# Attention scores in four 32-row bands of TensorE, in fp32, for a two-layer transformer block

### What is the reference?

```python
# layer 0, S=512, D=256, 16 heads of 16; bias is (16, 512, 512) per batch entry
x = ln(src) * (1 + scale) + shift              # scale, shift from the timestep
q, k, v = heads(x @ Wq + bq), heads(x @ Wk + bk), heads(x @ Wv + bv)
scores = q / sqrt(16) @ k.T + attention_bias   # fp32
scores = where(mask, -inf, scores)
x = x + softmax(scores) @ v @ Wo + bo
x = x + gelu2(ln(x) * g2 + beta2) @ W1 ... @ W2
# layer 1: the same without bias, with a causal mask, exact gelu, and a gate on the whole layer
```

### Which lines change?

Layer 0 and layer 1 now use the same scheme: queries and keys stay fp32, a chunk of 128 rows is four bands of 32 rows, each band holds two heads, and the queries are kept twice, with the other head's rows multiplied by zero. The four heads of a group go to four bands and four PSUM banks, and the next group waits until all four are drained. The bf16 parts and the twelve copies are gone. ScalarE reorders the layer 0 weights by head. The score banks take PSUM from the feed-forward chain, which has one bank (`psD`) and, where it stands alone, borrows one score bank. The bias ring has 24 buffers. The first ten bias tiles, in a fixed order, are asked for ahead of the branch, the wide constant rows are loaded in three pieces, and the slots of most stages are moved.

```diff
-PARTS = 3
-Q_ROLE = [0, 0, 1, 0, 2, 1]
-K_ROLE = [0, 1, 0, 2, 0, 1]
-BANDS, SHARES = 2, 4
+BANDS, SHARES = 4, 2
+SUBS = SHARES
-RING = 12
-RING1 = 4
-AHEAD = 3
-MASK_AHEAD = 5
+RING = 24
+SCORES_AHEAD = 4.2
+MAX_AHEAD = 3.1
+MAX_STEP = 0.75
+MASK_AHEAD = 7
+FIRST_LOADS = 10
...
-            at(s - AHEAD - (h % 2 if l else 0), "scores", n)
-            at(s - AHEAD + 0.1, "add_max", n)
-            at(s - AHEAD + 1.2, "from_max", n)
+            if j == 0:
+                at(s0 - SCORES_AHEAD, "scores", n // G)
+            at(s0 - MAX_AHEAD + MAX_STEP * j, "add_max", n)
+            at(s0 - MAX_AHEAD + MAX_STEP * j + 0.65, "from_max", n)
...
             for half in range(2):
-                at(s + 13.0 + half, "inner", u, half)
-                at(s + 14.2 + half, "add_inner_bias", u, half)
+                step = 1.0 if alone else 2.0
+                at(s + 12.3 + step * half, "inner", u, half)
+                at(s + 13.4 + step * half, "add_inner_bias", u, half)
...
-        psS = ps("psS", [P, 2, S])
+        psS = ps("psS", [P, G, S])
         psE = ps("psE", [P, 2, S])
-        psC = ps("psC", [P, S])
         psM = ps("psM", [P, S])
-        psD = ps("psD", [P, 2, S])
+        psD = ps("psD", [P, S])
...
-                    if i == BEFORE_ROLES - 1:
-                        for c in range(C):
-
-                            for cut_off, roles in zip((high0, middle0, parts0), ROLES_BY_PART):
-                                sp.wait_ge(cut_off, 2 * c + 2)
-                                for r in roles:
-                                    pair = part0_row[:, c, Q_ROLE[r]:PARTS + K_ROLE[r] + 1:PARTS + K_ROLE[r] - Q_ROLE[r], :]
-                                    sp.dma_start(qk6[r:ROWS:ROLES, c * H // C:(c + 1) * H // C, :, :], pair).then_inc(roles0[c], 16)
...
+            act.wait_ge(qk_in[0], 16)
+            for c2 in range(C):
+                for x in range(2):
+                    act.activation(wqk[0][:, :, x, c2 * P:(c2 + 1) * P].rearrange("p c (h d) -> p c h d", h=H // C),
+                                   by_dim[:, :, x, c2 * P:(c2 + 1) * P].rearrange("p c (d h) -> p c h d", h=H // C), ACT.Copy).then_inc(by_head, 1)
...
+                def keep_q0(c):
+                    wait_bank(act, plan, "Q", c)
+                    act.wait_ge(bq_split[0], SUBS)
+                    for sub in range(SUBS):
+                        ins = act.activation(queries[0][:, sub, c, :], bank_of(plan, "Q", c), ACT.Identity, scale=freq_sides[:, 1 + sub:2 + sub],
+                                             bias=bq_sub[0][:, sub, c:c + 1])
+                    ins.then_inc(drained_a, 1)
...
-                def scores(n):
-                    l, t, h = plan.steps[n]
-                    if l == 0 and h % (H // C) == 0:
-                        pe.wait_ge(roles0[h * C // H], N_ROLES)
-                    if l == 1 and h == 0:
+                def scores(g):
+                    l, t, h = plan.steps[G * g]
+                    c, sub = h // (H // C), h // G % SUBS
+                    if l == 0:
+                        wait_emptied(pe, plan, "Q", c)
+                        wait_emptied(pe, plan, "K", c)
+                    elif h == 0:
 
                         wait_emptied(pe, plan, "project_qk", t)
-                    if n >= 2:
-                        pe.wait_ge(s_drained, n - 1)
-                    w = plan.keys(n) * P
-                    if l == 0:
-                        q, k = qk6[:, h, 0, t * P:(t + 1) * P], qk6[:, h, 1, 0:w]
-                    else:
-                        c, share, band = h // (H // C), h // BANDS % SHARES, h % BANDS
-                        at, i = band * BAND_ROWS, plan.queries.index(t)
-                        q, k = queries1[at:at + BAND_ROWS, share, c, i * P:(i + 1) * P], keys1[at:at + BAND_ROWS, c, 0:w]
-                    pe.matmul(psS[:, n % 2, 0:w], q, k, start=True, stop=True).then_inc(s_filled, 1)
+                    if g:
+                        pe.wait_ge(s_drained, G * g)
+                    if plan.lent[g] is not None:
+                        wait_emptied(pe, plan, *plan.banks[plan.lent[g]][:-2])
+                    w, i = plan.keys(G * g) * P, t if l == 0 else plan.queries.index(t)
+                    for j in range(G):
+                        at = j * BAND_ROWS
+                        pe.matmul(psS[:, j, 0:w], queries[l][at:at + BAND_ROWS, sub, c, i * P:(i + 1) * P], keys[l][at:at + BAND_ROWS, c, 0:w],
+                                  start=True, stop=True).then_inc(s_filled, 1)
```

More of the change, by code:

```diff
@@ L169, in __init__ @@
             else:
-                at(s + 19.9, "store", t)
+                at(s + 18.1 + step, "store", t)
         self.order = [stage for _, _, stage in sorted(found)]
         empties = {"output": "v", "turn_rows": "a", "inner": "v", "outer": "v", "project_qk": "v", "project_v": "v"}
-        self.banks = [(*key, "a") for key in (("T", 0), ("T", 1))] + [("QK", i, "v") for i in range(2 * C)] + [("V", i, "v") for i in range(2)]
-        for stage in self.order:
[L176 to L179, removed]
@@ L180, in __init__ @@
-        self.bank_no = {key[:-1]: n for n, key in enumerate(self.banks)}
-        self.m_users = [stage for stage in self.order if stage[0] in ("turn_context", "turn_channels")]
+        alone = [u for u in range(len(self.units)) if u == len(self.units) - 1 or self.slot[H * u + H] - self.slot[H * u + H - 1] > H]
+        self.banks = list(START_BANKS)
+        self.scores_before = {}
+        self.lent = {}
+        scored = 0
+        for stage in self.order:
+            if stage[0] == "scores":
+                scored += G
+                self.lent[stage[1]] = next((n for n in range(len(self.banks) - 1, -1, -1) if self.banks[n][-1] == "S3"), None)
+            if stage[0] in empties and (stage[0] != "outer" or stage[2] == 0):
+                key = stage[:2] if stage[0] == "outer" else stage
+                u = stage[1] if stage[0] in ("output", "inner", "outer") else stage[2] if stage[:2] == ("turn_rows", "2") else self.units.index((0, stage[-1]))
+                place = "S3" if u in alone and self.banks[-1][-1] == "D" else "D"
+                self.banks.append((*key, empties[stage[0]], place))
+                self.scores_before[key] = scored
@@ L182, in __init__ @@
+        self.bank_no = {key[:-2]: n for n, key in enumerate(self.banks)}
         self.norms = [stage[1:] for stage in self.order if stage[0] == "inv_std"]
@@ L188, in emptied, with same_bank_before @@
     def emptied(self, n):
-        return sum(key[-1] == self.banks[n][-1] for key in self.banks[:n + 1])
+        return sum(key[-2] == self.banks[n][-2] for key in self.banks[:n + 1])
+    def same_bank_before(self, n):
+        return next((i for i in range(n - 1, -1, -1) if self.banks[i][-1] == self.banks[n][-1]), None)
     def by_vector(self, n):
@@ L200, in two_layers @@
     ramp = np.exp(np.arange(P, dtype=np.float32) * np.float32(-np.log(10000.0) / (P - 1))).astype(np.float32).reshape(P, 1)
-    share_of = np.arange(P) % BAND_ROWS // DH
-    shape_table = nc.inline_tensor(np.concatenate([ramp, *((share_of == i).astype(np.float32).reshape(P, 1) for i in range(SHARES))], axis=1))
+    sub_of = np.arange(P) // DH % SUBS
+    shape_table = nc.inline_tensor(np.concatenate([ramp, *((QSCALE * (sub_of == i)).astype(np.float32).reshape(P, 1) for i in range(SUBS))], axis=1))
     shape_dram = shape_table.ap()
@@ L224, in two_layers @@
         rows = sb("rows", [P, N_ROW])
-        freq_sides = sb("freq_sides", [P, 1 + SHARES])
-        bq_share = sb("bq_share", [P, SHARES, C])
+        freq_sides = sb("freq_sides", [P, 1 + SUBS])
+        bqk0 = sb("bqk0", [P, 2 * C])
+        bq_sub = [sb(f"bq_sub{l}", [P, SUBS, C]) for l in range(2)]
         step_i = sb("step_i", [P, 1], I32)
@@ L241, in two_layers @@
         hT2, hT1 = (sb(n, [P, 2, C, P]) for n in ("hT2", "hT1"))
-        qk6 = sb("qk6", [ROWS, H, 2, S], BF16)
-        keys1 = sb("keys1", [P, C, S])
-        queries1 = sb("queries1", [P, SHARES, C, SPLIT * P])
+        keys = [sb(f"keys{l}", [P, C, S]) for l in range(2)]
+        queries = [sb(f"queries{l}", [P, SUBS, C, n]) for l, n in ((0, S), (1, SPLIT * P))]
         vx = [sb(f"vx{l}", [P, T, VW * H + QW - VW]) for l in range(2)]
@@ L297, in two_layers @@
         v_step, stats_ready, rstd_ready, norm_ready, row_norm = (sem(n) for n in ("v_step", "stats_ready", "rstd_ready", "norm_ready", "row_norm"))
-        high0, middle0, parts0 = sem("high0"), sem("middle0"), sem("parts0")
-        roles0 = [sem(f"roles0_{c}") for c in range(C)]
-        bq_shared = sem("bq_shared")
+        by_head = sem("by_head")
+        bq_split = [sem(f"bq_split{l}") for l in range(2)]
         acted, gated = sem("acted"), sem("gated")
+        rows_shifted = sem("rows_shifted")
         rows_scaled, bo_added, b2_added, x1_set, x1_sub, x1_b2 = (sem(n) for n in (
@@ L306, in two_layers @@
         N_MADE, N_EMBED = 5, 15
-        N_ROLES = 16 * ROLES
```

(125 more changed lines are left out.)

218 lines of the change are left out of this document (114 added, 104 removed).

### What did one profiled run look like?

The page is one execution under the profiler, slowest core; times in us unless marked ns, Lnnn a source line. Parts: engine busy times, 40 slices in busy tenths (PEclk is TensorE's granted clock), DMA queues, the critical chain, the costliest instruction groups (busy, mean ns, idle before and its releaser), DMA issues.

```text
span 230.4 us, 4263 instructions; the slowest of 8 cores (220.3 to 230.4 us)
## 1 busy us (share of the span) xinstructions
PE 189.4 (82%) x1553; PEld 131.6 (57%) x1553; DVE 135.1 (59%) x365; ACT 111.6 (48%) x210; POOL 98.2 (43%) x100
## 2 busy tenths in 40 slices
PE   6699662958988569898998989986779899987994
PEld 2383241536556449677796777964664544654483
DVE  3572993389979995956958569433343435551321
ACT  2204202357787574758667586742121055865040
POOL 2233990344679579919799197400202000000110
PEclk9959998579999999999999999999999958999999
DMA  4999699549999996445545310000000000000000
GB/s 90 254 258 279 227 246 226 126 139 273 314 308 368 304 370 210 140 123 150 147 149 168 91 49 1 3 0 0 3 0 0 0 0 3 0 3 1 0 3 23
DMA packets 15611, 29.07 MB, mean 126 GB/s; under 512 B 1888, under 2 KB 5600, under 8 KB 14944
## 3 DMA queue, kind: packets, MB, share of 16 engines
q1 hardware_dynamic: 15584, 28.73, 43.3%
HBM read 25.45 MB, written 0.13 MB: 111 GB/s over the span
## 4 chain that ended last, share of the span: by engine, by line
PE 53%; DVE 22%; issue 6%; DMA 6%; ACT 6%; POOL 3%; SPq 2%; DVEq 0%; ACTq 0%
PE psE L638 11%; PE psD L712 8%; PE psS L630 8%; PE psD L698 7%; PE psC L657 7%; DVE tiles L875 3%; DMA tiles<-in_bias 3%; DMA res<-in_x 3%; ACT prob L491 2%; PE psD L679 2%; DVE tiles L883 2%; DVE work L830 2%; PE psS L612 2%; ACT tiles L483 2%; SPq L380 2%
## 5 line engine op out<-in xcount | busy, mean ns | idle before, releaser
L417 POOL TENSOR_TENSOR tiles<-tiles,mask_neg 128x512 f32<-128x512 f32 x64 | 77.9, 1245 | 28.9 <-DMA tiles<-in_bias 21.3
L491 ACT ACTIVATE prob<-psE 128x512 f32<-128x512 f32 x80 | 47.7, 597 | 35.4 <-PE psE L638 34.8
L875 DVE CUSTOM_DVE_ANT_0 tiles<-psS,tiles 128x512 f32<-128x512 f32 x64 | 43.5, 686 | 25.2 <-PE psS L630 24.9
L638 PE MATMUL psE<-ident,tiles 128*128 128x128 f32 x256 | 41.1, 285 | 9.1 <-DVE tiles L883 5.6
L483 ACT ACTIVATE tiles<-tiles,rmax 128x512 f32<-128x512 f32 x52 | 37.3, 719 | 17.0 <-DVE rmax L875 16.9
L638 PEld LDWEIGHTS psE<-ident,tiles 128*128 128x128 f32 x256 | 30.6, 146 | 19.4 <-ACT prob L491 8.5
L432 POOL TENSOR_TENSOR rstd<-var_eps,neg_half 128x1 f32<-128x1 f32 x9 | 4.9, 550 | 82.5 <-DVE var_eps L898 82.5
L630 PE MATMUL psS<-qk 96*128 96x512 bf16 x64 | 25.3, 397 | 8.0 <-DVE rmax L875 3.9
L657 PE MATMUL psC<-prob,vx 128*32 128x128 f32 x640 | 21.8, 277 | 2.4 <-ACT prob L491 2.4
L657 PEld LDWEIGHTS psC<-prob,vx 128*32 128x32 f32 x640 | 16.4, 110 | 8.1 <-ACT prob L491 5.3
L712 PE MATMUL psD<-w,work 128*128 128x256 f32 x80 | 18.9, 384 | 1.5 <-DVE work L942 1.5
(11 more groups left out here) (108 smaller groups left out, 236.1 us busy)
## 6 DMA issues: line engine op xcount, KB each, us to landing
tiles<-in_bias SPq DMA_DIRECT2D x64, 256.0 KB, 5.5
w<-in_w SPq DMA_DIRECT2D x4, 1024.0 KB, 10.3
qk<-work SPq DMA_DIRECT2D x12, 256.0 KB, 5.0
rows<-in_rows SPq DMA_DIRECT2D x1, 1024.5 KB, 8.5
wqk<-in_wqk SPq DMA_DIRECT2D x2, 512.0 KB, 9.5
res<-in_x SPq DMA_DIRECT2D x1, 512.0 KB, 6.4
prob<-in_wada SPq DMA_DIRECT2D x1, 512.0 KB, 8.5
wv<-in_wv SPq DMA_DIRECT2D x2, 256.0 KB, 9.1
```

The lines of the kernel that those rows point to most:

```text
L417: pool.tensor_tensor(tiles[:, i % RING, :], tiles[:, i % RING, :], mask_neg[:, t, :], ALU.add).then_inc(masked, 1)
L491: act.activation(prob[:, g % PROBS, j, 0:w, :].rearrange("p k q -> p (k q)"), psE[:, n % 2, 0:w * P], ACT.Exp, scale=-1.0)\
L638: mm = pe.transpose(psE[:, n % 2, k * P:(k + 1) * P], tile[:, k * P:(k + 1) * P], ident[:, :])
L875: dve.tensor_tensor_reduce(tile, psS[:, n % 2, 0:plan.keys(n) * P], other, 1.0, -3e38, ALU.add, ALU.max, rmax[:, n:n + 1]).then_inc(s_drai ...
```

### How long did it take before?

| what | value |
|---|---|
| median of 3 runs | 234.88 us (229.48 to 241.99) |
| the profiled execution | 232.23 us, span of its slowest core 230.4 us |
| spans of the cores | 220.3 to 230.4 us; the odd cores are the longest |
| busy, TensorE / VectorE / ScalarE / GpSimd | 82% / 59% / 48% / 43% of the span |
| chain that ended last, by engine | TensorE 53%, VectorE 22%, issue 6%, DMA 6%, ScalarE 6% |
| moved by DMA | 29.07 MB |

### What was predicted before the run?

The prediction took the kernel, where the change acts first, to wait for a preparation and not for an engine at its peak. Sum: 234.9 us less 20 (start) less 4 (scores) plus 2 (bank waits) = 213 us, range 204 to 224.

### Faster or slower?

Change in run time: +4.6%.

The changed kernel is slower: a median of 244.28 us over ten runs (lowest 240.57) against 231.88 us for the kernel before, run beside it; the ratio is 1.0455, with a 95% interval of 1.0377 to 1.0533. Forecast were 213 us. In some runs the cores of one die have a lower granted clock and take some per cent longer: medians are over all runs, ratios with their intervals over the others alone, and a difference "by the ratios" is that of two such ratios, times 232 us.

What follows compares the result with a forecast made beforehand.

Steps and rivals of the forecast that it cites:

- about 20 us go: Preparation ahead of the heads: the first score leaves PSUM near 28 us instead of 47.91 us, saving about 20 us.
- Four bands in about 1.1 to 1.4 us: Score matmuls on TensorE: if four bands overlap as two do, four heads take about 1.1 to 1.4 us.
- level or a little better in layer 0: Layer 0 scores: four heads in four bands cost no more than before, at 0.38 us of TensorE a head.
- In layer 1 the price of the scores: Layer 1 scores, two heads in 1.06 us before: 0.2 us a head better, 3 to 4 us over sixteen heads.
- The attention stretch keeps its pace: From 105 to 135 us TensorE is busy 27.79 of 30 us, so the stretch was to run as before.
- 2 us given back for the lone bank and the group's wait: Lone feed-forward bank and a whole group's wait for four drained banks: together an estimated 2 us lost.
- bands one after another: Four 32-row bands run serially: 0.65 us more per layer 0 head, 42 us against 20 saved, near 255 us; slower given 0.03.

### Why was the prediction wrong?

The main cause of the slowdown: scores in groups of four take four of the kernel's eight PSUM banks instead of two, and the two are taken from the projection and feed-forward chain (two banks to one) and from the values (which move in with the turned context). A chain matmul that waits for its only bank also holds up the heads behind it in TensorE's queue. A unit on an odd core (from the start of one unit's product with the second feed-forward matrix to that of the next) went from 29.3 to 35.1 us with the clock at full; TensorE's idle time in it from 2.2 to 6.5 us. With a second bank for the chain given back alone, at the price of one score matmul in four, the kernel took 232.53 us instead of 244.28, and its ratio to the kernel before was 1.0001 (0.9944 to 1.0058) instead of 1.0455. With all sharing gone it took 224.84 us over five runs, 0.97 of the kernel before. The converse, the kernel before with one bank for the chain and nothing left out, took 261.38 us against 231.29.

Point by point:

- **The start, "about 20 us go" ahead of the heads: mis-sized, the first step that failed.** The start of the changed kernel was forecast well: near 28 us, and VectorE's first pass over a score began at 29.53 us on the odd core. The start before was misread. The 47.91 us taken for the first score were VectorE's fifth pass over scores, and the first began at 38.42 us. The 7.95 us of DMA that were put down to the copies of bf16 parts were the load of a bias tile, which landed at 44.1 us, after four heads had had their pass. So 8.9 us went and not 20 (11.9 us on an even core, 34.6 to 22.7). With the value projections now between the heads, and with the group's wait there, 2 to 8 us of lead are left at the first unit's product with the second feed-forward matrix.
- **Four bands in about 1.1 to 1.4 us: right.** They take 1.07 us. The Trainium skill, "TensorE: Matmul & The Clock Gate", section "Measured speedup vs the span model", has the span of row-tiled matmuls as that of one plus a few ns for each more; the trace agrees, with 1.05 us for one head and 1.07 us for four.
- **Four heads "level or a little better in layer 0": wrong, by little.** 0.38 us is how long one bf16 score record lasts, but the next matmul began 0.22 us after it: 0.88 us for four heads before, 1.07 after, 3 us more over 16 groups. In layer 1 the price of the scores fell as forecast, from 2.12 to 1.07 us for four heads, 4.2 us over sixteen. The stretch as a whole gave less: from the third unit's product with the second feed-forward matrix to the end, the odd core took 76.8 us before and 75.1 us after.
- **"The attention stretch keeps its pace", with 2 us given back for the lone bank and the group's wait: the step that failed most.** The stretch was judged by busy time (27.79 of 30 us), which says nothing of what a smaller PSUM adds. On an even core four units took 121.0 us instead of 108.2. In the first three of them, at a clock of 0.98 and 1.00, TensorE was busy 72.7 and 72.9 us, and idle 18.7 instead of 6.6. Giving the chain its second bank back cut the three from 91.3 to 82.0 us, a bank for the values to 78.9, and two groups of scores at a time to 77.8, below the 79.4 of the kernel before. The values' place was not in the sum at all. The group's wait cost little there and more at the start: with it removed alone the kernel took 235.75 us, and the odd core came to its first product with the second feed-forward matrix at 82.9 us instead of 88.8.
- **The way to end slower that was named, bands one after another, did not happen.** The kernel ended slower by another way, which the sum had at 2 us.
- The sum also started from 234.9 us, the median of three runs; over ten it is 231.88.

The sum with the measured terms, for an even core (core 0): 12.8 us lost over four units, less 4.0 us of lead at the first of these products, and 2.6 us more in the end (27.8 us against 25.3) make 11.4 us, the difference of its spans (235.4 and 224.0). The 2.6 us stay with all sharing of PSUM gone (27.8 us), so they do not come from the banks; the moved stages or the clock of that stretch (0.93 against 1.00) are left as causes, and no run separates them.

In the same execution core 2, with the same program and a granted clock of 0.923 instead of 0.962, took 242.8 us; the slowest core sets the metric. In the three units the clock of core 2 was 0.91, and TensorE's busy time 77.8 us against 72.7 on core 0. With the chain's second bank given back core 2 had a clock of 0.955 and a span of 228.6 us. Why even cores are granted less now is not shown; more idle time of TensorE is what changed ahead of it.

The Trainium skill, "TensorEngine Tiling (Array Packing)", section "PSUM Bottleneck", warns that tiling speeds up TensorE and not the evacuation of PSUM. The trace agrees: four bands fill four banks in 1.07 us, and VectorE's passes follow each other 0.61 us apart at best, 2.4 us in all, and the next group waits until all four are done.

### What carries over to other kernels?

Before packing matmuls side by side, count the PSUM banks that the pack holds until its slowest reader is done, and ask whose they were: a bank taken from an in-order chain can be paid wherever one of its matmuls waits for an eviction, by everything behind it in TensorE's queue. A busy share of 90% does not show this; list which stage writes each bank and who empties it, and put a wait there for each pair that falls together. And measure a saving ahead of a stage from the first operation of its kind, not from the first that the chain shows.

### What did the runs show of the hardware?

- One fp32 score matmul over 32 rows and 512 columns takes 1.05 us of the chain, and four in four bands 1.07 us, at full clock. The fp32 pack costs TensorE more than four bf16 matmuls over 96 rows and 512 columns, 0.22 us each between other operations.
- A matmul's record is longer than its share of the queue: 0.38 us for the bf16 score, 0.22 us from its start (98.45 us) to that of the next operation behind it (98.67).
- With the same program in the same execution, core 0 (clock 0.962) took 235.4 us and core 2 (0.923) 242.8 us.
